# Typed projections and edge counting in one stage of a graph network kernel

## What was changed

The two stages become one. The edge lists are loaded ahead of the features, and the features go to the buffer `xn`, are normalized there in place, so that `res` is free for staging; half of `Wq` at a time is staged in it. Sixteen chunks are counted before the first projected tile, four of these ahead of the normalization; then one chunk is counted after each projected tile, from tile 4 to tile 39. ScalarE, not VectorE, copies the turned tile, and SyncE, not GpSimd, stores the projected one. The type mask is written from a kept column tile. The table gather comes after all projections, and its stores to DRAM, the copy of the normalized features and the zero fill of the expert input are waited for in the scan, at whose start ScalarE issues that fill. The features are read again into `res` in the softmax part. Several tiles now share SBUF (`wide`, `scores`, `res`).

```diff
+            EARLY = 4
+            BEFORE = 16
+            FROM = 4
+            def chunk_of(a):
+                return a + (BEFORE - FROM) if a.c >= FROM and has(a, BEFORE - FROM, NCH) else None
...
             def _(sp):
...
+                load_edges(ends[0][:], dst.rearrange("(n o) -> n o", o=1), e_in)
+                load_edges(ends[1][:], src.rearrange("(n o) -> n o", o=1), e_in)
+                sp.dma_start(xn[:, 0:d.FULL, :], x[0:d.FULL * P, :].rearrange("(b p) c -> p b c", p=P)).then_inc(x_in, 16)
...
+                load_edges(attr[:].rearrange("p c a -> p (c a)"), edge_attr, attr_in)
                 sp.wait_ge(row_copied, NTC)
                 sp.dma_start(lorow_dram.rearrange("(b r) c -> r b c", r=TC), rows_sb[:]).then_inc(rows_out, 16)
+                sp.wait_ge(x_sent, 16 * NB)
...
+                def step(a):
+                    store(a)
+                    if has(a, 4, TT):
+                        load(a + 4)
...
             def _(pool):
...
+                for b in range(NB):
+                    pool.wait_ge(xn_ready, b + 1)
+                    pool.sem_inc(pool_turn, 1)
+                    pool.indirect_dma_start(typed_x_dram[:, :], bass.IndirectOffsetOnAxis(ap=type_row[:, b:b + 1], axis=0),
+                                            xn[:, b, :], None).then_inc(x_sent, 16)
+                pool.wait_ge(qkv_stored[0], 16 * (TT - TT // 2))
+                pool.wait_ge(qkv_stored[1], 16 * (TT // 2))
+                for b in range(NB):
+                    pool.sem_inc(pool_turn, 1)
+                    pool.indirect_dma_start(tab[:, b, :], None, typed_kvq_dram[:, :],
+                                            bass.IndirectOffsetOnAxis(ap=type_row[:, b:b + 1], axis=0)).then_inc(tab_in[b // 5], 16)
...
             def _(dve):
...
+                dve.wait_ge(e_in, 64)
...
+                for c in range(EARLY):
+                    compare(At(0, c))
+                dve.wait_ge(x_in, 32)
+                layer_norm_stats(dve, var_ready, std_ready, link, xn, 1)
...
+                for n in range(2):
+                    dve.wait_ge(wq_in, 32 + 16 * n)
+                    fold_q(wcat[:, n * HALF:(n + 1) * HALF, 2 * PROJ:d.QKV], wq_st)
+                    dve.sem_inc(q_folded, 1)
+                    if n == 0:
+                        fold_q(bcat[:, 2 * PROJ:d.QKV], bq_st[:, :])
+                        for c in range(EARLY, BEFORE):
+                            compare(At(0, c))
+                def choose(a):
+                    wait_done(dve, qkv_ready, a, 2)
+                    dve.tensor_scalar(chosen_t[:, a.slot(2), :], own_type[:], tile_type[0:T, ds(a.t, 1)], None,
+                                      ALU.is_equal).then_inc(type_chosen, 1)
+                    c = chunk_of(a)
+                    if c is not None:
+                        compare(c)
+                walk(dve, TT, choose)
...
             def _(act):
+                act.dma_start(wq_st, Wq.rearrange("t (k p) c -> p (t k) c", p=P)[:, 0:HALF, :]).then_inc(wq_in, 16)
...
+                act.wait_ge(q_folded, 1)
+                act.dma_start(wq_st, Wq.rearrange("t (k p) c -> p (t k) c", p=P)[:, HALF:KT, :]).then_inc(wq_in, 16)
+                act.wait_ge(attr_in, 32)
+                for w in range(3):
+                    act.activation(erec[:, 0:EC, 1 + w], attr[:, :, w], ACT.Ln, bias=1.0)
...
+                copy_x(At(0, 0))
+                walk(act, TT, step)
...
             def _(pe):
...
+                def step(a):
+                    if has(a, 1, TT):
+                        turn_node(a + 1)
+                    if isinstance(a.t, int) and a.t == 0:
+                        pe.wait_ge(w_in, 64)
+                        pe.wait_ge(q_folded, 2)
+                    project(a)
+                    c = chunk_of(a)
+                    if c is not None:
+                        count(c)
+                for c in range(BEFORE):
+                    count(At(0, c))
+                turn_node(At(0, 0))
+                walk(pe, TT, step)
...
+                act.dma_start(sorted_dram.rearrange("(t p) c -> p t c", p=P), zeros[:].unsqueeze(1).broadcast_to([P, d.XT, D])).then_inc(zeros_out, 16)
                 walk(act, NCH, step)
...
+                            pool.dma_start(res[:, 0:d.FULL, :], x[0:d.FULL * P, :].rearrange("(b p) c -> p b c", p=P)).then_inc(x_back, 16)
```

More of the change, by code:

```diff
@@ L242, in gnn_ffn_kernel @@
         TT = d.TT
+        NCH = EC // C
+        CC = 2 * C
+        PADS = d.PADS
+        KT = T * KD
+        HALF = KT // 2
+        rows_out, tab_out, xn_saved, zeros_out, tail_set, x_back = [
+            nc.alloc_semaphore(name=n) for n in ("rows_out", "tab_out", "xn_saved", "zeros_out", "tail_set", "x_back")]
+        edges = ExitStack()
+        block_of = sbuf(edges, "block_of", [1, 2, ET], I32)
+        scores = sbuf(edges, "scores", [P, (2 * ET + 2) * H])
+        att_dst = scores[:, 0:ET * H].rearrange("p (i h) -> p i h", h=H)
+        keys = scores[:, ET * H:(2 * ET + 2) * H].rearrange("p (i h) -> p i h", h=H)
+        erec = scores[:, 0:ET * 8].rearrange("p (i w) -> p i w", w=8)
+        rel = sbuf(edges, "rel", [P, 2, ET])
+        table = ExitStack()
+        wide = sbuf(table, "wide", [P, KT * d.QKV])
+        wcat = wide[:].rearrange("p (k c) -> p k c", c=d.QKV)
+        tab = wide[:, 0:NB * ROW].rearrange("p (b c) -> p b c", c=ROW)
+        spare = res[:].rearrange("p b c -> p (b c)")
+        LW = NCH * 2 * C
+        lo_f = spare[:, 0:LW].rearrange("p (n w j) -> p n w j", w=2, j=C)
+        hi_f = spare[:, LW:2 * LW].rearrange("p (n w j) -> p n w j", w=2, j=C)
+        sort = ExitStack()
+        lane_h = sbuf(sort, "lane_h", [P, P], F16)
+        ident_h = sbuf(sort, "ident_h", [P, P], F16)
+        not_before = sbuf(sort, "not_before", [P, 4, P], F16)
+        base = sbuf(sort, "base", [P, 2, NB])
+        pad_row = sbuf(sort, "pad_row", [P, PADS], I32)
         with ExitStack() as ctx:
-            wcat = sbuf(ctx, "wcat", [P, T * KD, d.QKV])
-            wq_st = sbuf(ctx, "wq_st", [P, T * KD, PROJ])
+            wq_st = spare[:, 2 * LW:2 * LW + HALF * PROJ].rearrange("p (k c) -> p k c", c=PROJ)
+            past_at = 2 * LW + HALF * PROJ
+            past = spare[:, past_at:past_at + PADS * (NB - 1)].rearrange("p (j b) -> p j b", b=NB - 1)
+            past_tile = rel[0:NB]
             bcat = sbuf(ctx, "bcat", [T, d.QKV])
             bq_st = sbuf(ctx, "bq_st", [T, PROJ])
-            zeros = sbuf(ctx, "zeros_x", [P, D])
+            zeros = sbuf(ctx, "zeros", [P, D])
             groups = Groups(sbuf, ctx, "type", NB, T, TT)
@@ L264, in gnn_ffn_kernel @@
[L264 to L270, removed]
@@ L297, in _ @@
[L297 to L327, removed]
@@ L329, in _ @@
[L329 to L362, removed]
-                    dve.tensor_copy(x_t[:, h].rearrange("p k c -> p (k c)"), ps_t[:, h, 0:D]).then_inc(xt_ready, 1)
-                    dve.wait_ge(xt_ready, a.t * 2 + 1)
-                    dve.tensor_scalar(chosen_t[:, h, :], chosen_t[:, h, :], tile_type[0:T, ds(a.t, 1)], None, ALU.is_equal).then_inc(xt_ready, 1)
-                walk(dve, TT, copy_x)
@@ L385, in _ @@
-            @block.tensor
-            def _(pe):
-                pe.wait_ge(consts, 4)
-                pe.wait_ge(type_ready, 1)
-                pe.transpose(ps_t[:, 0, 0:NB], type_f[:], ident[0:NB, 0:NB]).then_inc(type_turned, 1)
-                pe.wait_ge(is_ready, 1)
-                pe.matmul(ps_n[:, 0, 0:NB * T], before[:], is_type[:].rearrange("p b t -> p (b t)"), start=True, stop=True)
-                pe.matmul(ps_n[:, 1, 0:NB * T], ones[:], is_type[:].rearrange("p b t -> p (b t)"), start=True, stop=True).then_inc(counted, 1)
-                def turn_node(a):
-                    h = a.slot(2)
-                    pe.wait_ge(node_in[a.slot(4)], (a.turn(4) + 1) * 16)
-                    if a.c >= 2:
-                        pe.wait_ge(xt_ready, a.t * 2 - 2)
-                    for k in range(KD):
-                        last = pe.transpose(ps_t[:, h, k * P:(k + 1) * P], nodes[:, a.slot(4), k * P:(k + 1) * P], ident[:])
-                    last.then_inc(turned, 1)
-                def project(a):
-                    h = a.slot(2)
-                    ty = pe.value_load(tile_type_i[0:1, ds(a.t, 1)], min_val=0, max_val=T - 1)
-                    pe.wait_ge(xt_ready, a.t * 2 + 2)
-                    wait_done(pe, qkv_copied, a, 2)
-                    for k in range(KD):
-                        pe.matmul(ps_qkv[:, h, 0:d.QKV], x_t[:, h, k, :], wcat[:, ds(ty * KD + k, 1), :].rearrange("p o c -> p (o c)"),
-                                  start=(k == 0), stop=False)
-                    pe.matmul(ps_qkv[:, h, 0:d.QKV], chosen_t[:, h, :], bcat[:], start=False, stop=True).then_inc(qkv_ready, 1)
-                def step(a):
-                    if not isinstance(a.t, int) or a.t + 1 < TT:
-                        turn_node(a + 1)
-                    if isinstance(a.t, int) and a.t == 0:
```

(156 more changed lines are left out.)

135 lines of the change are left out of this document (45 added, 90 removed).

## What the kernel has to compute

```python
def typed_linear(x, W, b, node_type):
    out = jnp.zeros((x.shape[0], W.shape[2]), x.dtype)
    for t in range(W.shape[0]):
        out = jnp.where((node_type == t)[:, None], x @ W[t] + b[t], out)
    return out
...
K = typed_linear(x, Wk, bk, node_type)      # x is layer-normalized, (3125, 256)
Q = typed_linear(x, Wq, bq, node_type)
V = typed_linear(x, Wv, bv, node_type)
...
att, v = edge_msgs(K[row], Q[col], V[row], e1, e2)
att_i, v_i = edge_msgs(K[col], Q[row], V[col], e2, e1)
att = seg_softmax(att, col, n)
att_i = seg_softmax(att_i, row, n)
...
agg = jax.ops.segment_sum(res, col, num_segments=n) + jax.ops.segment_sum(res_i, row, num_segments=n)
h = jnp.concatenate([agg, agg], axis=1)
o = typed_linear(h, Wa, ba, node_type)
y = o + x
...
x = x + graph_layer(_layernorm(x)); x = x + experts(_layernorm(x))
```

## Baseline

| what | value |
|---|---|
| median of three runs | 4105.96 us (4099.78 to 4109.89) |
| profiled execution | 4104.15 us, span 4102.5 us |
| first scattered row block of the nodes, last | 37.7 us, 72.2 us |
| table gather, issues | 224.4 to 255.5 us |
| DMA rate from about 264 to 295 us, the attributes alone under way | 26 to 27 GB/s |
| granted TensorE clock, 100 to 200 us, 300 to 400 us | 1.00, 0.50 |
| GpSimd busy, 500 to 700 us (scan) | 79% |

### Profiler output for the unedited kernel

How to read it: one execution, slowest core, us unless ns; L and a number is a source line. 1 busy time by engine, 2 the same in 40 slices (tenths; PEclk the granted TensorE clock), 3 DMA queues, 4 the chain that set the end, 5 groups by cost and what they waited for, 6 DMA issues and landing times. The chain is left out here.

```text
span 4102.5 us, 60954 instructions
## 1 busy us (share of the span) xinstructions
PE 2507.8 (61%) x12450; PEld 1457.8 (36%) x12451; DVE 2125.3 (52%) x4636; ACT 1233.1 (30%) x4692; POOL 1857.6 (45%) x1918
## 2 busy tenths in 40 slices
PE   1902355555266666666666478886887238099991
PEld 0401244444122222222222254444333225089991
DVE  3319755555155555555555577777777345411112
ACT  0200133333133322323233247753665001033330
POOL 3130377777657777777777513321333330400004
PEclk9955555555577877778778669996999675599995
DMA  8323111111156666666666836642555522155553
GB/s 277 136 87 138 48 44 49 49 49 44 55 176 210 204 206 201 208 203 203 207 203 209 141 87 178 175 127 83 173 174 174 202 87 93 64 189 180 179 178 99
DMA packets 436047, 593.97 MB, mean 145 GB/s; under 512 B 103915, under 2 KB 366944, under 8 KB 435457
## 3 DMA queue, kind: packets, MB, share of 16 engines
q1 hardware_dynamic: 355074, 364.76, 29.1%
q0 software_dynamic: 80912, 228.52, 18.5%
HBM read 410.41 MB, written 182.62 MB: 145 GB/s over the span
## 5 line engine op out<-in xcount | busy, mean ns | idle before, releaser
L1427 PE MATMUL ps_key<-xn,key_hot 128*128 128x260 f32 x1760 | 584.3, 433 | 83.0 <-DVE acc L1404 64.2
L1154 PE MATMUL ps_dst<-tab,node_hot 128*128 x880 | 608.6, 856 | 9.8 <-ACT xn L1095 9.8
L966 POOL DMA_INDIRECT messages_to_src<-xn,slot_st x440 | 428.8, 975 | 227.8 <-issue 142.0
L711 POOL DMA_INDIRECT edge_records<-rec_st,place x416 | 467.9, 1125 | 126.8 <-issue 126.8
L956 POOL DMA_INDIRECT kv<-node_rows,row_st x440 | 421.4, 958 | 145.4 <-issue 133.7
L1404 DVE TENSOR_TENSOR acc<-acc,ps_key 128x260 f32 x880 | 374.2, 425 | 157.4 <-PE ps_key L1427 105.0
L1427 PEld LDWEIGHTS ps_key<-xn,key_hot 128*128 128x128 f32 x1760 | 267.0, 190 | 399.9 <-DVE acc L1404 291.6
L1154 PEld LDWEIGHTS ps_dst<-tab,node_hot 128*128 128x128 f32 x880 | 236.0, 282 | 375.4 <-issue 375.3
L1095 ACT COPY xn<-ps_dst 128x384 f32<-128x384 f32 x220 | 105.2, 478 | 769.0 <-DVE prod L1027 769.0
L1017 DVE TENSOR_TENSOR ps_dst<-ps_dst,emb 128x128 f32<-128x128 f32 x220 | 64.8, 295 | 495.8 <-PE ps_dst L1154 495.2
L1140 PE MATMUL ps_rt<-ident,rec_group 128*32 128x128 f32 x110 | 34.0, 309 | 430.2 <-ACT rec_group L1059 421.1
(11 more groups left out here) (365 smaller groups left out, 4919.8 us busy)
## 6 DMA issues: line engine op xcount, KB each, us to landing
w<-in_L_ffn_W SPq DMA_DIRECT2D x57, 1024.0 KB, 5.0
messages_to_dst<-kv SPq DMA_DIRECT2D x110, 512.0 KB, 4.0
xn<-messages_to_dst SPq DMA_DIRECT2D x110, 512.0 KB, 3.7
xn<-messages_to_src SPq DMA_DIRECT2D x110, 512.0 KB, 3.6
lo_row<-lo_rows SPq DMA_DIRECT2D x52, 512.0 KB
rel_row<-rel_rows SPq DMA_DIRECT2D x110, 128.0 KB, 4.4
kvq_by_type<-qkv POOLq DMA_DIRECT2D x43, 252.0 KB, 2.3
w<-in_L_ffn_W SPq DMA_DIRECT2D x1, 8192.0 KB
```

Source lines behind the costliest of these rows:

```text
L711: pool.indirect_dma_start(rec_dram[:, :], bass.IndirectOffsetOnAxis(ap=place[:, s, j:j + 1], axis=0), rec_st[:, s, j, :], None).then_inc(s ...
L966: pool.indirect_dma_start(to_src_dram[:, :], bass.IndirectOffsetOnAxis(ap=slot_st[:, s, g:g + 1], axis=0), msg[:, s, g, :], None).then_inc ...
L1154: last = pe.matmul(ps_dst[:, g, 0:ROW], node_hot[:, h, g, :], tab[:, ds(at[g], 1), :].rearrange("p o c -> p (o c)"), start=True, stop=True)
L1427: pe.matmul(ps_key[:, g, 0:d.MSG], key_hot[:, a.slot(2), g, :], ring[:, a.slot(4), g, :], start=True, stop=True).then_inc(summed, 1)
```

## Measured

New time over old: 0.9743, so faster.

The kernel after takes 4000.07 us (median of four runs, 3995.44 to 4010.46), beside 4107.02 us before on the same chip: ratio 0.9743, 95% interval 0.9731 to 0.9755. It is faster by 107 us, 2.6%. The forecast was 3946 us, with 3985 us as the upper end of its range.

The account below looks back on a forecast made before the run. The prediction took the first 461 us to be two serial stages, with counting bound by VectorE and tiles by TensorE. It summed 4106 - 170 + 10 = 3946 us, range 3915 to 3985 us.

Parts of the forecast that it names:

- The main cause of the gain: First 461 us: counting moves beside loads and projections, so this part ends at about 292 us, 170 us less.
- the stretch behind the tiles: Last projection to scan: 45 us, as 8 for the last store, 31 for the gather, 6 for landing and barrier.
- The step that failed first: Projections: each of 36 tiles carrying a chunk takes 3.2 us on TensorE, so the projections last about 135 us.
- The second step that failed: Ahead of the projections: edge lists, early chunks and attributes delay the first projected tile from 88 to 112 us.
- The give-back of the later stages: Scan and softmax part: zero fill beside the scan and feature reload issued by GpSimd cost about 10 us.
- The rival: Projections: tile parts run serially at half clock, 5.1 + 3 us; projections 347 us, kernel about 4155 us; slower given 0.02.

## Looking back

### Why the prediction was half right, and what the time showed

**The main cause of the gain was right: 203 us leave the path between the projections and the scan.** Before, 250 us lay between the last projected tile and the scan: a barrier, a gather of 31 us, a wait for the edge attributes until 300 us, 140 us of counting, 17 us of prefix work. After, 47 us do, the gather and its edges. Of the 203 us, the profile shows 47 given back by a later first tile (135.6 us, before 88.4) and 52 by longer projections (175 us, before 123): 203 - 47 - 52 = 104, and the scan starts 104 us earlier. The kernel went from 4107 to 4000 us. The direction was right, and 45 us were forecast where 47 were measured for the stretch behind the tiles.

**The step that failed first is the price of a tile with a chunk.** It was put at 3.2 us, 2.8 plus up to 0.6 for sixteen short matmuls, 135 us in all. It measured 3.8 to 4.3 us, and 5.1 to 6.2 us in six tiles where the granted clock fell to half; 175 us in all, 40 us over the forecast, some 10 of them in those six tiles. The sum of matmuls was not wrong: the chunk cost TensorE 0.42 us. What it left out is a register load of the tile's type, some 0.3 us with another 0.6 us of register work behind it on TensorE's sequencer. Before, that work ran beside the long matmuls of the tile ahead. Behind sixteen matmuls that take 0.42 us together it lay open, and the weights matmul came 0.78 us and more after the turn of the next tile where 0.25 us is enough. With only the load moved ahead of the count the tile took 3.17 us, the projections 138.5 us, and the kernel 3974.7 us, 25 us less: the forecast's own tile price, reached by moving one load. The granted clock was 0.92 over the projections with the idle gaps and 0.98 with them gone; that the gaps caused the drop was not tested apart.

**The second step that failed is the start, put at 112 us and measured at 135.6.** The list of what delays it was right (edge lists ahead of the features, four chunks ahead of the normalization, twelve beside the scatter, the attributes), but the 24 us of delay were not added up from any of them, and the list holds several gates of which the last to open decides. One is the scatter. VectorE waited for the edge lists until 27.9 us, prepared them and wrote four chunks (10.7 us), so that the normalization began at 44.3 us in place of 15.4 and the first block was scattered at 66.6 us in place of 37.7; beside the twelve later chunks GpSimd issued a block every 2.69 us in place of 1.26; so the scatter ended near 117 us, not 73. The other is the attribute load: at the share of one DMA engine (26 GB/s in the kernel before, alone under way) it landed only at 129.8 us, and the second half of `Wq` and the first node tiles landed with it. Taking the attribute load away alone moved the start to 122.2 us; loading and normalizing the features first alone, to 132.0 us; both, to 111.2 us and the kernel to 3975.3 us. So the forecast's start came about only with both of these delays out of the way.

**The give-back of the later stages was a miss in the other direction.** 10 us were allowed for the zero fill beside the scan and the reload of the features; from the scan's start to the end the span took 3636.1 us, before 3640.9. This is read from one execution of each kernel, and the three other executions of the kernel after took 4 to 15 us longer than the one profiled, so most of this miss may be the spread between executions. Together: 24 for the start, 40 for the tiles, 2 behind them, less 15 here, make the profiled execution 51 us slower than forecast; the median was 54 us over.

**The rival, that the parts of a tile run one after another at half clock, 8.1 us a tile, came true in no run as such.** Six tiles ran at half clock in part, none took over 6.2 us. (Its sum was off too: a stage that ends at 504 us in place of 461 gives 4149 us, or 4159 with the 10 us of the later stages, not 4155.)

**How little of the gain is the interleaving.** With the 36 chunks put behind the last tile the kernel took 4016.4 us, 16 us more than with them beside the tiles: there they cost 52 us of longer projections, behind them 97 us of VectorE under which the gather hides. So some 90 of the 107 us come from the rest of the change (earlier loads, sixteen chunks counted among them, the gather beside counting or prefix work, one barrier less), which no run divides further. With the register load moved ahead of the count the interleaving is worth 42 us (3974.7 beside 4016.4).

### What to carry to other kernels

When short instructions are put between long ones on an engine, look for what its sequencer did under cover of the long ones, register loads above all: place these behind the longest queued instruction, and price the slot by the start of the next instruction, not by the sum of busy times. A load that runs at the share of one DMA engine (26 GB/s here) can hold back the loads under way beside it and behind it: look at what lands with it, and put it last or split it otherwise (neither was tried here). When two gates open within some ten microseconds of each other, a run with one taken away shows only the distance to the next; take both away to see what they cost together.

### What the runs showed of the hardware that was not expected

- A register load from SBUF on TensorE's sequencer takes about 0.3 us (its group over the whole of the kernel after is below), and with the register work and waits behind it some 0.95 us passed until the dependent matmul started.

```profile
L639 PEldq TENSOR_LOAD <-tile_type_i x43: 297/303/586, 134.7 to 304.2; - x43
```

- GpSimd's indirect DMA issue took 2.38 us beside VectorE's f16 comparison of two SBUF tiles and 0.96 us without it; 25 gathers were issued in 64.6 us beside the chunks and in 30 us without.
- TensorE's granted clock fell from 1.00 to 0.50 in stretches of the projections (for instance 202 to 214 us) after tiles with a pause of 0.36 to 0.69 us ahead of each; tiles with the same pauses from 217 to 265 us ran at 1.00. With the pauses gone it was 0.98 over the projections.
- Open: with the register load moved, the scan in the profiled execution lasted 665 us in place of 653, at 1143 ns for each record scatter in place of 1114, so that of an earlier start of the scan by 38 us 14 were left at the end of the profiled execution, and 25 in the medians.
